# Graph network kernel: whole groups on PE in the copying passes, no joining copy, and a new order in the first and the tensor passes

### What does this kernel compute?

```python
# L0: messages from a product with 8 edge attributes
m = silu(einsum('ei,ej,ijh->eh', x[dst], edge_attr_8, W_msg_tp) * c) @ W_msg_lin * c2
agg = segment_sum(m, src)
...
# L1, twice: plain copy of node rows
agg = segment_sum(h[src], dst)
...
# L2: plain copy again, scaled by degrees (they are counted once)
deg = segment_sum(ones, dst) + 1
agg = segment_sum(h[src] * dinv[src] * dinv[dst], dst)
...
# L3, first tensor product: per-edge weights out of a small network
w = relu(edge_attr_48 @ w1 + b1) @ w2 + b2          # 16*16 + 16*4 = 320 per edge
msg_s = einsum('ei,eij->ej', x[dst], wa); msg_v = einsum('ei,eij,ec->ejc', x[dst], wb, sh1)
out = segment_mean([msg_s, msg_v], src)
...
# L3, second: 16 scalars and 4 vectors of 3 are gathered
path_a = einsum('ei,eij->ej', s[dst], wa)
path_b = einsum('eic,ec,eij->ej', v[dst], sh1, wb)  # v.sh1 is 4 numbers per edge
out = segment_mean(path_a + path_b, src)
```

### Which lines change?

In the copying passes PE does turn, gather and scatter for whole groups and no longer in halves that alternate. In e2 and e3 the gather writes to two pairs of PSUM banks in turn. In e1 ACT copies the turned matrices straight into the bfloat16 buffer that is stored, PE gathers from that buffer with the table in three bfloat16 parts (`table_parts`, as e2 and e3 do already), and POOL's copy `narrow` is gone. In the first pass `multiply` has a lag of 3 turns instead of 2 and stands behind the first half of `turn`, `turn_x` stands behind its second half, the offsets are fetched behind the waits of the gather, and ACT's order is another. In the tensor passes the fetch is the first stage of a turn. In the second one the gathered row holds its 12 vector parts first, then the 16 scalars, then (written by `dot`) the 4 dot products, so that `contract` reads 20 numbers in a row from it and the copy of the scalars to `zj` is gone.

```diff
     LAG = 1 if counts else 0
     SLAG, OPG = 2, 2 if counts else 1
     R2, R3 = 2, 3
+    RG = 1 if counts else 2
     LOADS = 16 if counts else 32
     with ExitStack() as ctx:
         W = Pass(K, name, ctx)
...
         zero = W.sb("zero", [P, BANK], BF16)
-        ohT = W.sb("ohT", [P, R2, SB * P]) if counts else half
...
         acc = W.ps("acc", [P, NBANK * BANK])
         if counts:
             turn_ps = W.ps("turn", [P, 2, BANK])
-        gps = W.ps("gps", [P, 2, BANK])
+        gps = W.ps("gps", [P, RG, 2, BANK])
         loaded = [W.sem(f"loaded{k}") for k in range(U)]
         W.sp_go, W.pe_go, W.act_go, W.pool_go, W.dve_go = (W.sem(f"{e}_go") for e in ("sp", "pe", "act", "pool", "dve"))
         stored = [W.sem(f"stored{k}") for k in range(U)]
-        ready, narrowed = W.sem("ready"), W.sem("narrowed")
+        ready = W.sem("ready")
         turned, copied, gathered, masks, messages = (W.sem("turned"), W.sem("copied"), W.sem("gathered"), W.sem("masks"),
                                                      W.sem("messages"))
         converted, outers, scattered = W.sem("converted"), W.sem("outers"), W.sem("scattered")
...
                 sp.dma_start(rows[:, k, :, :], rows_v[:, bass.ds(n * SB, SB), C0:ROW]).then_inc(loaded[k], 16)
 
             def store(n, k):
-                done(sp, narrowed, n + 1)
+                done(sp, copied, n * 2 + 2)
                 sp.sem_inc(W.sp_go, 1)
             load_loop(W, sp, load, O)
...
             pe.wait_ge(ready, 1)
             clear_banks(W, pe, acc, zero, NBANK)
 
-            def turn(G, h):
-                if h == 0:
-                    pe.wait_ge(loaded[G.k], G.use * 16 + 16)
+            def turn(G):
+                pe.wait_ge(loaded[G.k], G.use * 16 + 16)
+                pe.sem_inc(W.pe_go, 1)
+                done(pe, copied, G.n * 2)
+                pe.sem_inc(W.pe_go, 1)
+                for h in range(2):
+                    for t in range(4):
+                        ins = pe.matmul(turn_ps[:, h, t * P:(t + 1) * P],
+                                        lows[:, G.k, h * 4 + t, 4 * (C_LOS - C0):4 * (C_LOS - C0) + P], ident[:],
+                                        start=True, stop=True)
+                    ins.then_inc(turned, 1)
+
+            def gather(G):
+                if not counts:
+                    pe.wait_ge(loaded[G.k], G.use * LOADS + LOADS)
                     pe.sem_inc(W.pe_go, 1)
-                done(pe, copied, G.n * 2 + h - 1)
+                elif isinstance(G.n, int) and G.n == NGR - 1:
+                    done(pe, copied, NGR * 2)
+                    pe.sem_inc(W.pe_go, 1)
+                done(pe, masks, (G.n - RG + 1) * 2)
                 pe.sem_inc(W.pe_go, 1)
-                for t in range(4):
-                    ins = pe.matmul(turn_ps[:, h, t * P:(t + 1) * P],
-                                    lows[:, G.k, h * 4 + t, 4 * (C_LOS - C0):4 * (C_LOS - C0) + P], ident[:],
-                                    start=True, stop=True)
-                ins.then_inc(turned, 1)
-
-            def gather(G, h):
-                if h == 0:
-                    O.fetch(pe, G)
-                if counts:
-                    done(pe, copied, G.n * 2 + h + 1)
-                elif h == 0:
-                    pe.wait_ge(loaded[G.k], G.use * LOADS + LOADS)
+                O.fetch(pe, G)
+                for t in range(SB):
+                    to, at = gps[:, G.k % RG, t // 4, t % 4 * WS:(t % 4 + 1) * WS], bass.ds(O.at["gather"][t], WS)
+                    for part in range(3):
+                        ins = pe.matmul(to, half[:, G.k, t * P:(t + 1) * P], table[:, part, at], start=part == 0, stop=part == 2)
+                    if t % 4 == 3:
+                        ins.then_inc(gathered, 1)
+
+            def scatter(G):
+                if isinstance(G.n, int) and G.n + SLAG >= NGR:
+                    O.fetch(pe, Group(None, G.n + SLAG))
+                done(pe, outers, (G.n + 1) * OPG)
+                done(pe, converted, G.n + 1)
                 pe.sem_inc(W.pe_go, 1)
-                done(pe, masks, G.n * 2 + h - 1)
-                pe.sem_inc(W.pe_go, 1)
-                for t in range(h * 4, h * 4 + 4):
-                    to, at = gps[:, h, t % 4 * WS:(t % 4 + 1) * WS], bass.ds(O.at["gather"][t], WS)
-                    if counts:
-                        ins = pe.matmul(to, ohT[:, G.k % R2, t * P:(t + 1) * P], table[:, at], start=True, stop=True)
-                        continue
-                    for part in range(3):
-                        ins = pe.matmul(to, ohT[:, G.k, t * P:(t + 1) * P], table[:, part, at], start=part == 0, stop=part == 2)
-                ins.then_inc(gathered, 1)
-
-            def scatter(G, h):
-                late = isinstance(G.n, int) and G.n + SLAG >= NGR
-                if h == 0:
-                    if late:
-                        O.fetch(pe, Group(None, G.n + SLAG))
-                    done(pe, outers, (G.n + 1) * OPG)
-                    done(pe, converted, G.n + 1)
-                    pe.sem_inc(W.pe_go, 1)
-                for t in range(h * 4, h * 4 + 4):
+                for t in range(SB):
                     ins = pe.matmul(acc[:, bass.ds(O.at["scatter"][t], WIDE)], ohlo[:, G.k % R3, t, :], outer[:, G.k % R3, t, :],
                                     start=False, stop=False, skip_group_check=True)
-                if h == 1:
-                    ins.then_inc(scattered, 1)
-            turns = [[(0, lambda G, h=h: turn(G, h))] if counts else [] for h in range(2)]
-            run_groups(pe, turns[0] + [(LAG, lambda G: gather(G, 0)), (LAG + SLAG, lambda G: scatter(G, 0))]
-                       + turns[1] + [(LAG, lambda G: gather(G, 1)), (LAG + SLAG, lambda G: scatter(G, 1))])
+                ins.then_inc(scattered, 1)
+            run_groups(pe, ([(0, turn)] if counts else []) + [(LAG, gather), (LAG + SLAG, scatter)])
 
         @block.vector
         def _(v):
...
                 done(v, gathered, G.n * 2 + h + 1)
                 v.sem_inc(W.dve_go, 1)
                 v.tensor_tensor(masked[:, G.k % R2, h, :].rearrange("p (t f b) -> p t f b", t=4, f=F),
-                                gps[:, h, :].rearrange("p (t f b) -> p t f b", t=4, f=F),
+                                gps[:, G.k % RG, h, :].rearrange("p (t f b) -> p t f b", t=4, f=F),
                                 lows[:, G.k, h * 4:h * 4 + 4, 4 * (C_HOT - C0):4 * (C_HOT - C0) + HS].unsqueeze(2).to_broadcast(
                                     [P, 4, F, HS]), ALU.mult).then_inc(masks, 1)
 
...
 
             def copy_turned(G, h):
                 done(act, turned, G.n * 2 + h + 1)
-                done(act, gathered, (G.n - R2) * 2 + h + 1)
-                if h == 0:
-                    done(act, narrowed, G.n - R2 + 1)
-                nc.scalar.copy(ohT[:, G.k % R2, h * BANK:(h + 1) * BANK], turn_ps[:, h, :]).then_inc(copied, 1)
+                act.sem_inc(W.act_go, 1)
+                if not (isinstance(G.n, int) and G.n < U):
+                    done(act, gathered, (G.n - U) * 2 + h + 1)
+                    act.sem_inc(W.act_go, 1)
+                    if h == 0:
+                        act.wait_ge(stored[G.k], G.use * 16)
+                        act.sem_inc(W.act_go, 1)
+                nc.scalar.copy(half[:, G.k, h * BANK:(h + 1) * BANK], turn_ps[:, h, :]).then_inc(copied, 1)
 
             def convert(G):
                 if not counts:
...
 
         @block.gpsimd
         def _(pool):
-            start(pool, outers, narrowed)
+            start(pool, outers)
 
             def spread(G):
                 done(pool, messages, G.n + 1)
...
                                         msg[:, G.k % R3, :, :].unsqueeze(2).to_broadcast([P, SB, HD, F]), ALU.mult
                                         ).then_inc(outers, 1)
 
-            def narrow(G):
-                done(pool, copied, G.n * 2 + 2)
-                pool.sem_inc(W.pool_go, 1)
-                if not (isinstance(G.n, int) and G.n < U):
-                    pool.wait_ge(stored[G.k], G.use * 16)
-                    pool.sem_inc(W.pool_go, 1)
-                nc.gpsimd.tensor_copy(half[:, G.k, :], ohT[:, G.k % R2, :]).then_inc(narrowed, 1)
-            run_groups(pool, ([(0, narrow)] if counts else []) + [(LAG, spread)])
+            run_groups(pool, [(LAG, spread)])
 
 
 def first_pass(K, name, table, acc_out):
...
                 ins.then_inc(turned, 1)
 
             def gather(G):
-                O.fetch(pe, G)
                 done(pe, copied, G.n * 2 + 2)
                 done(pe, masks, G.n)
+                pe.sem_inc(W.pe_go, 1)
+                O.fetch(pe, G)
                 for t in range(SB):
                     ins = pe.matmul(gps[:, t * WD:(t + 1) * WD], ohT[:, G.k, t * P:(t + 1) * P],
                                     table[:, bass.ds(O.at["gather"][t], WD)], start=True, stop=True)
...
                                     start=False, stop=False, skip_group_check=True)
```

(34 more changed lines are left out.)

### What does the profiler show before the change?

One profiled execution on the slowest core, in us unless ns is written; L12 is line 12 of the kernel. 1 busy time (PEld: TensorE's weight loads), 2 busy tenths in 40 slices (PEclk: granted clock), 3 DMA queues, 4 the chain that ended last, 5 costly groups with the idle time before them and its releaser, 6 DMA issues. The chain is left out here.

```text
span 22781.4 us, 495617 instructions
## 1 busy us (share of the span) xinstructions
PE 16708.0 (73%) x138743; PEld 13296.7 (58%) x138750; DVE 14953.8 (66%) x26069; ACT 8003.1 (35%) x14131; POOL 10810.5 (47%) x9795
## 2 busy tenths in 40 slices
PE   2111111112888889999998999999999988888888
PEld 1000000001888878998998996666666975555555
DVE  5555555555555556666776776666666468888888
ACT  1555555554333334553222222222222531111111
POOL 2656665664222224553322334666666445555554
PEclk9555555555999999999999999999999999999999
DMA  4111111111444444444554555555555543333333
GB/s 161 62 59 62 63 59 60 60 61 57 128 128 128 128 120 108 128 128 111 117 117 99 117 117 130 145 146 145 145 146 136 100 98 105 105 105 105 105 105 89
DMA packets 4636501, 2444.55 MB, mean 107 GB/s; under 512 B 4048081, under 2 KB 4106401, under 8 KB 4635633
## 3 DMA queue, kind: packets, MB, share of 16 engines
q1 hardware_dynamic: 4509554, 2225.89, 37.5%
q0 software_dynamic: 100000, 205.00, 2.3%
q10 hardware_dynamic: 26718, 11.43, 0.2%
HBM read 1679.57 MB, written 761.96 MB: 107 GB/s over the span
## 5 line engine op out<-in xcount | busy, mean ns | idle before, releaser
L617 POOL DMA_INDIRECT edge_rows<-rows,place x3125 | 3058.3, 979 | 2162.7 <-DVE place L520 1081.5
L555 PE MATMUL counter_ps<-ones_b,ident_b 128*128 128x325 bf16 x3125 | 717.2, 412 | 4340.0 <-DMA edge_rows<-pad 2047.0
L1415 POOL TENSOR_TENSOR e_prod<-e_prod 128x640 f32<-128x640 f32 x1776 | 2592.0, 1459 | 2418.4 <-DVE e_prod L1335 2418.4
L555 PEld LDWEIGHTS counter_ps<-ones_b,ident_b 128*128 128x128 bf16 x3125 | 398.1, 131 | 4659.6 <-DMA edge_rows<-pad 2059.5
L1299 PE MATMUL e_w<-w,e_hT 49*128 49x320 f32 x14208 | 2878.4, 482 | 281.4 <-DVE e_prod L1335 270.4
L884 DVE TENSOR_TENSOR e_masked<-e_gps,e_rows 128x512 f32<-128x512 f32 x2664 | 1835.2, 689 | 1449.6 <-PE e_gps L855 770.9
L867 PE MATMUL e_acc<-e_outer,e_ohlo 128*128 128x64 f32 (+1 forms) x21312 | 2772.3, 273 | 2.8 <-POOL e_outer L940 2.8
L867 PEld LDWEIGHTS e_acc<-e_outer,e_ohlo 128*128 128x128 f32 x21312 | 2592.7, 192 | 3.5 <-issue 3.4
L940 POOL TENSOR_TENSOR e_outer<-e_rows,e_msg 128x512 f32<-128x512 fp8e4 x1332 | 1404.8, 1055 | 2323.9 <-DVE e_msg L892 2323.9
L1399 ACT ACTIVATE e_hT<-e_misc 128x512 f32<-128x512 f32 x888 | 530.1, 597 | 5204.1 <-PE e_misc L1280 5204.1
L592 ACT ACTIVATE far<-iota_b,meta_s 128x128 bf16<-128x128 bf16 x6250 | 1968.4, 390 | 1049.3 <-issue 1048.4
(11 more groups left out here) (268 smaller groups left out, 29880.6 us busy)
## 6 DMA issues: line engine op xcount, KB each, us to landing
e_ohT<-turned_targets SPq DMA_DIRECT2D x888, 512.0 KB
e_rows<-edge_rows SPq DMA_DIRECT2D x1776, 144.0 KB
turned_targets<-e_ohT SPq DMA_DIRECT2D x444, 512.0 KB, 3.0
e_half<-turned_sources SPq DMA_DIRECT2D x888, 256.0 KB
e_rows<-edge_rows SPq DMA_DIRECT2D x444, 304.0 KB
e_rows<-edge_rows SPq DMA_DIRECT2D x444, 272.0 KB
turned_sources<-e_half SPq DMA_DIRECT2D x444, 256.0 KB, 2.2
e_attrs<-edge_rows SPq DMA_DIRECT2D x444, 256.0 KB
```

The costliest lines, as they stand in the source:

```text
L617: pool.indirect_dma_start(K.rows_d, bass.IndirectOffsetOnAxis(place[:, s, k:k + 1], axis=0), rows[:, s, k, :], None).then_inc(scattered[s] ...
L1415: nc.gpsimd.tensor_tensor(a[:, :, :, 0:half], a[:, :, :, 0:half], a[:, :, :, half:NQ], ALU.add).then_inc(halved, 1)
```

### How fast was the old version?

| what | value |
|---|---|
| PE busy, share of the span | 16708.0 us, 73% |
| DVE busy | 14953.8 us, 66% |
| POOL busy | 10810.5 us, 47% |
| ACT busy | 8003.1 us, 35% |
| PE in the first pass, 5700 to 8400 us | 263 of each 300 us |
| gather of 8 tiles in the first pass (L1044, PE), by the timeline | 1.99 us |
| mask, total in the first pass (L1100, L1093, DVE), mean | 692 ns, 1209 ns |
| message, copy of half the turned matrices (L1135, L1125, ACT), mean | 310 ns, 586 ns |
| multiply of a group in the first pass (L1057, PE), by the timeline | 1.16 us |
| gather of half a group in e1 and in e2 (L852, L855, PE), by the timeline | 1.11 us, 0.83 us |

### What did the forecast say?

PE's floor of 8.3 us a turn bounds the second tensor pass, a ring of 6.2 to 6.3 us the first pass. Gains of 390 + 90 + 175 + 110 = 765 us, less 8, gave 22025 us (21900 to 22180).

### What happened to the run time?

New time over old: 0.9708, so faster.

The changed kernel takes 22116.05 us (median of 8 runs, 22087.11 to 22151.92) against 22779.81 us for the kernel before on the same chips. The ratio is 0.9708, 95% interval 0.9697 to 0.9718: about 664 us less. The forecast was 22025 us in a range of 21900 to 22180.

What follows compares the result with a forecast made beforehand.

Steps and rivals of the forecast that it cites:

- three of its terms: Forecast gains: first pass 110 us, second and third copying pass 90 us, first copying pass 175 us.
- the floor: PE's busy time as limit: 8.3 us a turn in the second tensor pass, 291.3 of 300 us in two copying passes.
- the new ring: First pass: a closed chain from half turn to ACT's second copy, 6.2 to 6.3 us a turn, gaining 110 us.
- the fetch, which the prediction took for gone: First pass: PE's wait of about 0.3 us a turn behind the offsets' fetch was to go.
- cheaper gathers: First copying pass: half gather falls from about 1.11 to 0.83 us, taken as 0.16 us for each of two halves.
- the wait for POOL's copy: First copying pass: 0.1 us a turn, part of the 0.4 us a turn (175 us) forecast there.
- the cost of the fetch: First copying pass: no term for fetching the offsets was set against the gain of 0.4 us a turn.
- The 8 us set against the gain for the three table parts: Whole kernel: some 8 us subtracted from the 765 us gain for the three table parts.

### Why was the prediction nearly right in sum, partly by luck, and wrong in three of its terms?

**Main cause, shown.** Most of the 664 us comes from the second tensor pass, whose turn went from 9.28 to 8.21 us (475 us over 444 turns). The cause is DVE's copy of the 16 scalars, 1.29 us a turn, which the new layout of the gathered row makes needless. With that copy alone put back, the kernel took 22600.13 us, 484 us more than the changed one, and the turn was 9.30 us. PE and DVE pass one pair of PSUM banks to and fro there, and the copy of 1.29 us came back as 1.04 us a turn in which PE waited for DVE. Of the gain 0.66 us a turn came with the copy gone and the fetch of the offsets left in its old place; the other 0.41 us needed the fetch moved as well.

**The second tensor pass: right, a little short.** The prediction saw that DVE and PE wait for each other, let PE's busy 8.3 us become the floor once the copy is gone, and took 8.4 us a turn, 390 us in all; measured were 8.21 us and 475 us. PE is busy 299.70 of 300 us now, so the floor is where the pass stands, but PE's busy time came out 0.1 us lower than before, and none of the 0.1 us allowed above it was needed. The two edits in that pass do not simply add up. The turn was 9.28 us with both old, 9.30 with the fetch first and the copy kept, 8.62 with the copy gone and the fetch in the gather (that kernel took 22313.77 us), and 8.21 with both new. So the fetch is worth nothing while DVE is the later one, and 0.41 us a turn once it is not.

**The first tensor pass: right.** The prediction gave nothing for it. PE was busy 299.43 of 300 us before and 299.44 after, and the place of the fetch moved nothing there, in either kernel.

**The first pass: the sign was wrong.** The prediction saw the new ring (first half turn, multiply, gather, mask, total, message, second copy, and the half turn again) and put it at 6.2 to 6.3 us, a gain of 110 us. It measured 6.67 us from start to start, against 6.49 us for the old order: a loss of 80 us. With the first pass alone put back, the kernel took 22038.78 us, 77 us less. The step that failed is the sum of the ring from busy times alone. It left out hand-overs that the trace shows: 0.27 us of PE before the gather, put down to issue (the fetch, which the prediction took for gone), 0.17 us from the gather's end to the mask, and 0.14 us from the copy's end to the next half turn. Together they are 0.58 us, and the forecast gain was 0.25. At three other joints the next instruction starts 0.06 to 0.09 us before the one ahead has ended, which gives 0.24 us back, and the unrounded busy times add up to 6.31 us and not 6.2; so the ring is 6.67 us. The fetch had not gone: PE's gap for issue before the gather was 208 us over the 444 turns, 0.47 us each (the prediction read 0.3), and is 126 us now, 0.28 us each. The ring itself was right: moving the second copy ahead of the message, out of the ring, gave a turn of 6.00 us and 21823.18 us, 293 us below the changed kernel.

**The second and third copying pass: right sign, too small.** The failed step is the floor: the prediction took the part of a turn in which PE was not busy, 0.1 us, as all that was to be had, 90 us. Measured were 0.23 us a turn, 205 us. PE's busy time itself fell, from 291.31/300 x 3.50 = 3.40 us to 295.24/300 x 3.27 = 3.22 us a turn for the same products. In these passes the busy time of overlapped products is therefore not a floor; the weight loads came nearer to one (277.84/300 x 3.50 = 3.24 us before, 289.99/300 x 3.27 = 3.16 us after). The gain hangs on the second pair of banks: with whole groups and one pair the busy time was 3.43 us, the turn 3.75 us, and the kernel took 22560.41 us. Half groups with two pairs were not run, so how much of the gain is the banks' alone stays open.

The Trainium skill, Perfetto Trace Analysis, section Identifying the Most-Contended Engine, says that matmul busy time is not a good measure of how close a kernel is to its limit, and to use the share of the peak arithmetic rate and the share of weight loads instead; in these passes the trace agrees, with 3.40 us of busy time that shrank to 3.22. The same page, section Matmuls, says that independent groups of matmuls should rotate through PSUM banks, so that one group is read out while the next is computed; the 444 us that the single pair cost agree with it, though here a part of the price may be the fetch that stood behind the wait for the masks: no run separates the two.

**The first copying pass: half of the forecast.** Forecast were 0.4 us a turn, 175 us, from cheaper gathers and the wait for POOL's copy; measured 0.17 us, 76 us. The cheaper gather came: loading its weights takes 1.49 us for the 24 bfloat16 products of a group, against 1.94 us for the 16 float32 instructions of two halves. The step that failed is the cost of the fetch, which the sum had at nothing: it now stands between the turn stage (0.6 us of PE work) and the gather, and lies open, 54.2 us of PE in a stretch of 1200 us (24.0 us before). With the fetch ahead of the turn stage, where the scatter's 1.95 us cover it, the turn was 3.75 us and the kernel took 22008.54 us, 108 us less.

The Trainium skill, TensorE: Matmul & The Clock Gate, section on weight-path perf modes, says that the fast weight load is on for 128 weights that are not FP32 and is about twice as fast. The profile's mean of one load, 99 ns in bfloat16 against 192 ns in float32, agrees.

The kernel took 22116 us against a forecast of 22025 us. That it came so near is in part luck, because errors cancelled: the first pass came out about 190 us longer and the first copying pass 100 us longer than forecast, the other two copying passes 115 us and the second tensor pass 85 us shorter. The 8 us set against the gain for the three table parts had no row behind them; the trace puts the stretch in which that table is made at about 12 us longer.

### What carries over to other kernels?

Add a ring up from start to start in the trace, not from busy times: three of its joints cost 0.14 to 0.27 us each here, and a forecast gain of 110 us became a loss of 80. Put a register fetch (about 1.1 us here, an estimate from the gaps around it) behind the longest stretch of queued PE work, and not behind a wait that another engine releases late. Moving it was worth 108 us in one pass, 198 us in another, nothing in a third where PE was busy 299.5 of 300 us either way, and nothing in the one of the 198 us as long as DVE's copy was still there. When an engine's order is fixed, an independent copy should not stand behind a stage that waits on the critical ring: one such swap gave 293 us.

### What did the runs show of the hardware that was not expected?

As an estimate from two gaps, PE's sequencer takes about 1.1 us for the fetch of a group's 16 offsets: 1.21 us from the end of the masks to the gather's weight load in a copying pass with one pair of banks, and 1.12 us from the start of the weights product, whose four instructions it had to issue first, to the gather's load in the second tensor pass. Both hold the hand-over too, so they are upper bounds. The profile shows the fetch only as a gap called issue, and only for the part that no queued product covers (0.28 and 0.31 us of PE in those two places).

PE's busy time is not a fixed price of its products. The same 24 bfloat16 and 16 float32 products of a turn count as 3.40 us of PE in alternating halves, as 3.43 us in whole groups with one pair of banks, and as 3.22 us in whole groups with two pairs, at a granted clock of 1.00 in all three stretches. So the grouping alone does not shorten them. The 24 gather products count as 1.66 us where the load of their weights starts only with them, and as 1.50 us where it starts while the scatter is still running, as here in the changed kernel with two pairs (the scatter ends at 12502.89):

```profile
12500.94 1.95 PE L863 MATMUL e_acc<-e_outer,e_ohlo 128*128 128x64 f32 x16
...
12502.61 1.44 PEld L852 LDWEIGHTS e_gps<-tab_parts,e_half 128*128 128x128 bf16 x24
12502.73 1.50 PE L852 MATMUL e_gps<-tab_parts,e_half 128*128 x24
...
```

An open fetch or wait before them therefore costs more than the idle time that the profile lists.
